# A LoRA feed-forward kernel on one core: loads ahead of x 4 in rows of 32 KB, W in two pairs and three groups of four

## The chip, the cores and the metric

The kernel runs on one core of a Trainium2 chip. The metric is the device time of one execution in microseconds; three runs of the kernel before took 230.62, 230.66 and 231.36 us, median 230.66. The profiled execution, from which all rows here come, took 230.82 us, with a span of 229.0 us from its first to its last instruction.

## The reference

For a batch of 8 (b) with 512 tokens (s) of 2048 features, all in float32:

```python
def cond(x, A, B, ids):            # rank 16, one of 8 adapters for each b
    Bx = einsum('bni,bri->bnr', x, B[ids])
    return einsum('bnr,bor->bno', Bx, A[ids])

def ffn(x, W_org, lora_down, lora_up, lora_keys, Wq):   # 8 experts of rank 64, keys of 128
    base = einsum('bsi,oi->bso', x, W_org)
    q = einsum('bi,ki->bk', x.mean(axis=1), Wq)
    coeffs = softmax(einsum('bk,ek->be', q, lora_keys) / sqrt(128))
    h = einsum('bsi,eir->bser', x, lora_down)
    delta = einsum('be,bser,ero->bso', coeffs, h, lora_up)
    return base + delta

y = x + ffn(cond(x, A, B, ids), W_org, lora_down, lora_up, lora_keys, Wq)
```

What goes into `ffn` has rank 16 for each b, so the kernel multiplies the small matrices first and never forms the 2048 wide input of `ffn`.

## The kernel before

**Work.** The features are cut into C = 16 chunks of 128. All eight adapters' A matrices side by side make 128 columns, so one set of 128x128 weights for each chunk (`a_sb`) serves every adapter. `gq_chunk` (lines 213 to 219) multiplies them with the concatenated down matrices and Wq, `w_chunk` (221 to 231) with W, both summed over the 16 chunks in PSUM; W's sum is P, copied to `p_sb`. `pick_gt_and_wat` and `ka_products` turn the first two sums into small matrices. For each b then: `bx` multiplies x of this b with the adapter's B in four quarters q, `add_quarters` adds them, ScalarE copies the 16x512 result to `xr`; `scores`, a softmax on VectorE and ScalarE and a scaling of the down product follow; `pick_m` (rows of P) and `delta` (the up matrices with the scaled product) give the 16x2048 matrix M of this b; `updates` multiplies M with `xr`, and VectorE's `add_update` (line 448) adds the result from PSUM to x in place, two chunks at a time, eight times for each b. A store then writes x, now y.

**Places in SBUF.** `xs` has four slots of 16 chunks of x (C * S = 32 KB in each partition). x b lives in slot b % 4. Before x 1, 2 and 3 arrive, their slots hold other data: slot 1 the table of B matrices (`b_all`), from which GpSimd copies the eight picked ones; slots 2 and 3 a ring of eight W chunks (`w_ring`), and the end of slot 3 and what lies before it the `gq` matrices. So W chunks of the ring's second half wait for gq products (`gq_used`), later ones for earlier chunks' products (`w_used`), x 1 for GpSimd's copies (`b_picked`), x 2 and x 3 for W products.

**Order.** Each engine's order is written out by hand. All DMAs of data are issued from SyncE (SP), one queue, in the order of the lines from 179 on; a wait in it holds back all behind it. A load is 128 rows, one for each partition. Before, W comes in eight pairs of chunks (rows of 16 KB, `load_w`, line 159), every x in two halves of eight chunks (`load_x`, 165), up in two halves (176), gq in four parts (150). y goes out in halves (`store`, 171); `PIECES` cuts the halves of y 0 and y 7 once more, into quarters of 1 MB. From x 4 on a half's load waits for the store of the half that was in its place (`stored`), and SP alternates between a store and a load, with the load one store behind (`LAG`). In TensorE's order W's chunks, x 0's first products and the first `delta` products are interleaved (main part below); the products of x b + 1 and b + 2 are interleaved with the updates of b.

Of the kernel before, what the change touches and what calls it, by code (L numbers as in the profile page):

```python
# [11 lines left out]
TILE = 32  # L12


def lora_ffn(nc, x, ids, head, b_tab, w_gq, w_main, up, y):
    NB, XH, _, HC, S = x.shape
    C = XH * HC
# [7 lines left out]
    WP, _, WN, O = w_main.shape  # L25
    GP, _, GN, GW = w_gq.shape
    KE = up.shape[1]
# [11 lines left out]
    assert NA * R == P and E == 2 * KE and O == OJ * S and XC == OJ and K == P and GP * GN == C and WP * WN == C  # L39
# [3 lines left out]
    with ctx:  # L43
# [39 lines left out]
        W_PLACE = (0, 1, 2, 3, 0, 2, 1, 3)  # L83
        GQ_FIRST = (0, 4, 10, 16)
        W_FIRST = (None, None, None, None, 0, 2, 1, 3)
# [10 lines left out]
        w_in = [sem(f"w_in{n}") for n in range(WP)]  # L96
        x_in = [[sem(f"x_in{i}_{h}") for h in range(XH)] for i in range(SLOTS)]
        stored = [[sem(f"stored{i}_{h}") for h in range(XH)] for i in range(SLOTS)]
        PIECES = [HQ if b in (0, LAST) else 1 for b in range(NB)]
        b_in = sem("b_in")  # L100
        b_picked = sem("b_picked")
        up_in = [sem(f"up_in{i}") for i in range(2)]
# [41 lines left out]
        def half_in_dram(t, b, h, first=0, end=HC):  # L144
            return t[b, h, :, first:end, :].rearrange("p c t -> p (c t)")

        @block.sync
        def _(sp):
# [4 lines left out]
            def load_w(n):  # L153
                if W_FIRST[n] is not None:
                    sp.wait_ge(w_used, (W_FIRST[n] + 1) * WN)
                elif GQ_FIRST[n]:
                    sp.wait_ge(gq_used, GQ_FIRST[n])
                at = W_PLACE[n] * WN
                sp.dma_start(w_ring[:, at:at + WN, :].rearrange("p n m -> p (n m)"),
                             w_main[n, :, :, :].rearrange("p n m -> p (n m)")).then_inc(w_in[n], 16)  # L160

            def load_x(b, h):
                if b >= SLOTS:
                    sp.wait_ge(stored[b % SLOTS][h], 16 * PIECES[b - SLOTS])
                sp.dma_start(chunks(b, h * HC, HC), half_in_dram(x, b, h)).then_inc(x_in[b % SLOTS][h], 16)  # L165

# [7 lines left out]
            def load_up(i):  # L174
                ks = slice(i * KE // 2, (i + 1) * KE // 2)
                sp.dma_start(up_sb[:, ks, :].rearrange("p k m -> p (k m)"),
                             up[:, ks, :].rearrange("p k m -> p (k m)")).then_inc(up_in[i], 16)
# [365 lines left out]
```

## Time and profile before

| | us |
|---|---|
| median of three runs | 230.66 |
| profiled execution | 230.82 |
| its span | 229.0 |
| TensorE (PE) busy | 204.7 |
| VectorE (DVE) busy | 83.5 |
| ScalarE (ACT) busy | 24.8 |
| bytes moved | 95.65 MB, 418 GB/s over the span |

An engine's busy time is the time in which it had an instruction under way; matmuls overlap, so a busy TensorE isn't one at its peak. The DMA share is the mean busy share of the core's 16 DMA engines; it can read slightly above 1, since neighbouring packets overlap at their ends. A DMA of 2 MB or 1 MB is cut in 128 rows, eight for each DMA engine, and each engine ends its part with a small record that counts towards the semaphore. "To landing" is the time from the start of the issuing instruction to the count of all 16.

### The profile page before, as it was taken

The page shows a single profiled execution, that of the slowest core. Times are in us where ns is not written, and L with a number is a line of the kernel's source. Part 1 is how long each engine was busy: PE and PEld are TensorE (multiplying, and loading weights), DVE is VectorE, ACT ScalarE, POOL GpSimd, SP SyncE. Part 2 cuts the span into 40 slices and gives each one's busy share as a digit, 9 for nine tenths or more (in the row PEclk, how much of TensorE's full clock was granted, in tenths as well). Part 3 has the DMA queues.
Part 4 walks back from the last instruction along what each step waited for, and adds up shares of the span by engine and source line. Part 5 has one row for each costly group of instructions (what it writes and reads, how often), then busy time and mean ns, then how long its engine had stood idle before and what let it go on. Part 6 is the DMA issues. An engine that isn't in the chain of part 4 may idle for free.

```text
span 229.0 us, 2489 instructions
## 1 busy us (share of the span) xinstructions
PE 204.7 (89%) x1088; PEld 70.7 (31%) x1088; DVE 83.5 (36%) x105; ACT 24.8 (11%) x62; POOL 3.0 (1%) x12
## 2 busy tenths in 40 slices
PE   7699999999999999999999999988299879997910
PEld 3255554333444233232232322322012212232300
DVE  1000000000100000288494975935641933594930
ACT  2000110001200000220221202212101200221000
POOL 0000040000000000000000000000000000000000
PEclk9999999999999999999999999999859967999555
DMA  6999999999999999999999999999999999999995
GB/s 237 429 429 436 425 434 418 446 424 426 432 424 424 432 424 426 432 421 425 422 435 412 429 422 435 424 424 429 434 424 418 446 418 438 426 424 441 414 429 222
DMA packets 7498, 95.65 MB, mean 418 GB/s; under 512 B 832, under 2 KB 832, under 8 KB 832
## 3 DMA queue, kind: packets, MB, share of 16 engines
q1 hardware_dynamic: 7488, 95.51, 98.5%
q8 instruction: 8, 0.13, 0.2%
q14 instruction: 2, 0.02, 0.0%
HBM read 61.95 MB, written 33.55 MB: 417 GB/s over the span
## 4 chain that ended last, share of the span: by engine, by line
PE 57%; DMA 33%; DVE 5%; SPq 0%; issue 0%; ACT 0%
PE y_ps L226 25%; DMA out_y<-xs 23%; PE bx_ps L262 7%; PE y_ps L308 7%; PE m_ps L293 7%; DMA xs<-in_x 6%; PE y_ps L218 6%; DVE xs L448 5%; DMA xs<-in_w_gq 3%; PE m_ps L284 2%; PE y_ps L219 2%; PE bx_ps L269 1%; PE y_ps L238 0%; PE m_ps L275 0%; SPq L165 0%
## 5 line engine op out<-in xcount | busy, mean ns | idle before, releaser
L448 DVE TENSOR_TENSOR xs<-y_ps,xs 128x1024 f32<-128x1024 f32 x64 | 75.0, 1218 | 45.4 <-PE y_ps L308 45.3
L226 PE MATMUL y_ps<-xs,head_sb 128*128 128x512 f32 x128 | 57.6, 599 | 0.0
L308 PE MATMUL y_ps<-xr,m_sb 16*128 16x512 f32 x256 | 45.7, 704 | 1.2 <-ACT m_sb L401 0.7
L262 PE MATMUL bx_ps<-xs,b_sb 128*32 128x512 f32 x256 | 33.6, 623 | 8.8 <-DMA xs<-in_x 8.8
L226 PEld LDWEIGHTS y_ps<-xs,head_sb 128*128 128x128 f32 x128 | 23.5, 190 | 31.0 <-issue 30.9
L293 PE MATMUL m_ps<-up_sb,g_scaled 128*16 128x512 f32 x256 | 30.6, 610 | 0.0
L308 PEld LDWEIGHTS y_ps<-xr,m_sb 16*128 16x128 f32 x256 | 14.5, 198 | 30.7 <-DVE xs L448 12.4
L218 PE MATMUL y_ps<-xs,head_sb 128*128 128x512 f32 x32 | 16.5, 596 | 2.2 <-DMA xs<-in_w_gq 2.2
L262 PEld LDWEIGHTS bx_ps<-xs,b_sb 128*32 128x32 f32 x256 | 6.8, 110 | 26.4 <-issue 23.9
L293 PEld LDWEIGHTS m_ps<-up_sb,g_scaled 128*16 128x16 f32 x256 | 6.9, 100 | 23.3 <-issue 20.2
L471 DVE COPY p_sb<-y_ps 128x512 f32<-128x512 f32 x2 | 1.4, 692 | 30.2 <-PE y_ps L226 30.2
L428 DVE TENSOR_REDUCE neg_max<-m_ps 128x1 f32<-128x8 f32 x8 | 1.2, 156 | 29.7 <-PE m_ps L275 29.7
L401 ACT COPY m_sb<-m_ps 128x512 f32<-128x512 f32 x8 | 4.7, 586 | 52.2 <-PE m_ps L293 50.0
L284 PE MATMUL m_ps<-p_sb,pick 128*16 128x512 f32 x64 | 10.1, 709 | 0.0
L385 ACT COPY xq<-bx_ps 128x512 f32<-128x512 f32 x8 | 4.7, 586 | 41.7 <-PE bx_ps L262 41.7
L269 PE MATMUL bx_ps<-xq,head_sb 128*128 128x512 f32 x16 | 8.9, 638 | 0.0
L219 PEld LDWEIGHTS y_ps<-xs,head_sb 128*128 128x128 f32 x32 | 6.1, 190 | 7.6 <-issue 7.6
L460 DVE COPY q_sb<-y_ps 128x128 f32<-128x128 f32 x1 | 0.3, 292 | 20.2 <-PE y_ps L219 20.2
L315 PE MATMUL m_ps<-xq 128*128 128x512 f32 x6 | 5.5, 1087 | 1.5 <-DVE xq L450 1.5
L389 ACT ACTIVATE xr<-bx_ps 128x512 f32<-128x512 f32 x8 | 4.8, 597 | 14.5 <-PE bx_ps L269 14.5
L219 PE MATMUL y_ps<-xs,head_sb 128*128 128x128 f32 x32 | 6.1, 274 | 0.0
L218 PEld LDWEIGHTS y_ps<-xs,head_sb 128*128 128x128 f32 x32 | 4.9, 192 | 3.8 <-issue 3.8
(33 smaller groups left out, 37.6 us busy)
## 6 DMA issues: line engine op xcount, KB each, us to landing
xs<-in_x SPq DMA_DIRECT2D x16, 2048.0 KB, 15.7
out_y<-xs SPq DMA_DIRECT2D x12, 2048.0 KB, 19.1
xs<-in_w_main SPq DMA_DIRECT2D x8, 2048.0 KB, 19.9
out_y<-xs SPq DMA_DIRECT2D x8, 1024.0 KB, 10.4
xs<-in_w_gq SPq DMA_DIRECT2D x4, 1280.0 KB, 11.8
up_sb<-in_up SPq DMA_DIRECT2D x2, 2048.0 KB, 25.1
head_sb<-in_head SPq DMA_DIRECT2D x1, 1104.5 KB, 5.3
xs<-in_b_tab SPq DMA_DIRECT2D x1, 1024.0 KB, 16.4
```

The lines of the kernel that those rows point to most:

```text
L218: nc.tensor.matmul(g_ps, a_sb[:, c, :], gq[:, c, 0:ER], **on)
L219: nc.tensor.matmul(q_ps[:, 0:K], a_sb[:, c, :], gq[:, c, ER:GW], **on).then_inc(gq_used, 1)
L226: mm = nc.tensor.matmul(y_ps[:, j * S:(j + 1) * S], a_sb[:, n, :], w_ring[:, at, j * S:(j + 1) * S], start=(n == 0), stop=(n == C - 1))
L262: mm = nc.tensor.matmul(bx_ps[at:at + TILE, :], b_sb[:, b, c * R:c * R + TILE], chunks(b, c), start=(c < 4), stop=(c >= C - 4))
L269: nc.tensor.matmul(bx_ps[:, :], sum_sb, xq[:, :], start=True, stop=True).then_inc(x_mm, 1)
L284: mm = nc.tensor.matmul(m_ps[TILE * j:TILE * j + R, :], pick[:, b, :], p_sb[:, j * S:(j + 1) * S], start=first, stop=end)
L293: mm = nc.tensor.matmul(m_ps[TILE * j:TILE * j + R, :], g_scaled[:, k, :], up_sb[:, k, j * S:(j + 1) * S], start=first, stop=end)
L308: mm = nc.tensor.matmul(y_ps[:, bank * S:(bank + 1) * S], m_sb[rows, b % 2, i * P:(i + 1) * P], xr[rows, b % 2, :], start=True, stop=True)
L315: nc.tensor.matmul(m_ps[:, :], xq[:, 0:P], xq[:, :], start=True, stop=True)
L385: nc.scalar.copy(xq[:, :], bx_ps[:, :]).then_inc(xq_done, 1)
L389: nc.scalar.activation(xr[:, b % 2, :], bx_ps[:, :], ACT.Copy, accum_out=x_sum[:, :]).then_inc(xr_done, 1)
L448: nc.vector.tensor_tensor(at, y_ps[:, pair:pair + 2 * S], at, ALU.add).then_inc(y_added, 1)
```

## The change

It concerns what SP issues and two places in TensorE's order.

- W comes in five DMAs (`W_PARTS`): chunks 0 and 1, 2 and 3, 4 to 7, 8 to 11, 12 to 15. The groups of four have rows of 32 KB. Chunks lie in the ring in plain order (`n % RING`). Chunks 4 to 7 wait for all 16 gq products; 8 to 11 for four W chunks' products, 12 to 15 for eight.
- x 0 to 3 are loaded whole, in rows of 32 KB (`load_first_x`); x 2 waits for 12 W chunks' products, x 3 for all 16. The up matrices come in one DMA.
- x and y lie as (b, partition, chunk, token) in DRAM, so that a half from x 4 on, and a half of y, is 16 KB out of each 32 KB.
- y 0 and y 7 are stored in halves like the others.
- TensorE multiplies W's chunks 2 to 5 ahead of x 0's first product, and the chunks behind it move accordingly; `delta`'s first product has one wait for up.

SP's order (the DMAs in the program's order, with what each waits for), before:

```order
L159 DMA xs<-in_w_main 128x4096 [waits gq_used]
L184 DMA xs<-in_b_tab 128x2048
L165 DMA xs<-in_x 128x4096
L159 DMA xs<-in_w_main 128x4096 [waits gq_used]
L165 DMA xs<-in_x 128x4096
L159 DMA xs<-in_w_main 128x4096 [waits gq_used]
L159 DMA xs<-in_w_main 128x4096 [waits w_used]
L176 DMA up_sb<-in_up 128x4096
L159 DMA xs<-in_w_main 128x4096 [waits w_used] x2
L176 DMA up_sb<-in_up 128x4096
L159 DMA xs<-in_w_main 128x4096 [waits w_used]
L165 DMA xs<-in_x 128x4096 [waits b_picked]
```

and after, the same stretch and what comes behind it up to the first load of x 4:

```order
L163 DMA xs<-in_w_main 128x4096 [waits gq_used]
L190 DMA xs<-in_b_tab 128x2048
L163 DMA xs<-in_w_main 128x8192 [waits gq_used]
L172 DMA xs<-in_x 128x8192
L163 DMA xs<-in_w_main 128x8192 [waits w_used]
L182 DMA up_sb<-in_up 128x8192
L163 DMA xs<-in_w_main 128x8192 [waits w_used]
L172 DMA xs<-in_x 128x8192 [waits b_picked]
L172 DMA xs<-in_x 128x8192 [waits w_used] x2
L178 DMA out_y<-xs 128x4096 [waits y_added] x2
L169 DMA xs<-in_x 128x4096 [waits stored0_0]
```

x 0 stands behind chunks 4 to 7 instead of half before and half between them, and all of up stands ahead of chunks 12 to 15, where before chunks 12 and 13 stood ahead of up's second half.

TensorE's order from the end of the first W chunks to the first `delta` product and chunk 12 (`y_ps` from `head_sb` are W's chunks, four matmuls each; `bx_ps` x 0's products), before:

```order
L226 MATMUL y_ps<-xs,head_sb 128x512 [waits w_in1]
L226 MATMUL y_ps<-xs,head_sb 128x512 x7
L262 MATMUL bx_ps<-xs,b_sb 32x512 [waits x_in0_0,pad_set,b_picked]
L262 MATMUL bx_ps<-xs,b_sb 32x512 x7
L226 MATMUL y_ps<-xs,head_sb 128x512 [waits w_in2]
L226 MATMUL y_ps<-xs,head_sb 128x512 x7
L262 MATMUL bx_ps<-xs,b_sb 32x512 [waits x_in0_1]
L262 MATMUL bx_ps<-xs,b_sb 32x512 x7
L226 MATMUL y_ps<-xs,head_sb 128x512 [waits w_in3]
```

and after:

```order
L227 MATMUL y_ps<-xs,head_sb 128x512 [waits w_in1]
L227 MATMUL y_ps<-xs,head_sb 128x512 x7
L227 MATMUL y_ps<-xs,head_sb 128x512 [waits w_in2]
L227 MATMUL y_ps<-xs,head_sb 128x512 x7
L266 MATMUL bx_ps<-xs,b_sb 32x512 [waits x_whole0,pad_set,b_picked]
L266 MATMUL bx_ps<-xs,b_sb 32x512 x7
L227 MATMUL y_ps<-xs,head_sb 128x512 x8
L266 MATMUL bx_ps<-xs,b_sb 32x512 x8
L227 MATMUL y_ps<-xs,head_sb 128x512 [waits w_in3]
```

Four W chunks instead of two stand between the last pair of waits and x 0's first product; ahead of `delta`'s first product four chunks stood in a row behind `scores`, now two. The wait before chunk 12 was for a pair (`w_in6`) and is now for the group 12 to 15 (`w_in4` after):

```order
L293 MATMUL m_ps<-up_sb,g_scaled 16x512 [waits g_scaled_done,up_in0]
L293 MATMUL m_ps<-up_sb,g_scaled 16x512 x3
L226 MATMUL y_ps<-xs,head_sb 128x512 [waits w_in6]
L226 MATMUL y_ps<-xs,head_sb 128x512 x3
L293 MATMUL m_ps<-up_sb,g_scaled 16x512 x4
```

```order
L297 MATMUL m_ps<-up_sb,g_scaled 16x512 [waits g_scaled_done,up_in]
L297 MATMUL m_ps<-up_sb,g_scaled 16x512 x3
L227 MATMUL y_ps<-xs,head_sb 128x512 [waits w_in4]
L227 MATMUL y_ps<-xs,head_sb 128x512 x3
L297 MATMUL m_ps<-up_sb,g_scaled 16x512 x4
```

The diff, its host part cut:

```diff
--- before.py
+++ after.py
@@ -10,11 +10,13 @@
 
 P = 128
 TILE = 32
+W_PARTS = ((0, 2), (2, 4), (4, 8), (8, 12), (12, 16))
 
 
 def lora_ffn(nc, x, ids, head, b_tab, w_gq, w_main, up, y):
-    NB, XH, _, HC, S = x.shape
-    C = XH * HC
+    NB, _, C, S = x.shape
+    XH = 2
+    HC = C // XH
     AW = C * P
     XC = 4
     XP = C // XC
@@ -22,8 +24,9 @@
     NA = b_tab.shape[1]
     R = b_tab.shape[2] // C
     HW = head.shape[1]
-    WP, _, WN, O = w_main.shape
+    O = up.shape[2]
     GP, _, GN, GW = w_gq.shape
+    WN = 4
     KE = up.shape[1]
     ER = KE * P
     K = GW - ER
@@ -36,7 +39,7 @@
     PAIRS = 3
     BW = C * R + R
     SCORE_SCALE = 1.0 / (S * float(K) ** 0.5)
-    assert NA * R == P and E == 2 * KE and O == OJ * S and XC == OJ and K == P and GP * GN == C and WP * WN == C
+    assert NA * R == P and E == 2 * KE and O == OJ * S and XC == OJ and K == P and GP * GN == C
     assert C * GW <= (2 * C + 1) * S
 
     ctx = ExitStack()
@@ -80,9 +83,8 @@
         b_all = xs[:, C * S:C * S + NA * C * R]
         w_ring = xs[:, 2 * C * S:2 * C * S + RING * O].rearrange("p (n m) -> p n m", n=RING)
         gq = xs[:, 4 * C * S - C * GW:4 * C * S].rearrange("p (c m) -> p c m", c=C)
-        W_PLACE = (0, 1, 2, 3, 0, 2, 1, 3)
-        GQ_FIRST = (0, 4, 10, 16)
-        W_FIRST = (None, None, None, None, 0, 2, 1, 3)
+        W_GQ = (0, 4, 16)
+        W_BEGIN = {first: i for i, (first, _) in enumerate(W_PARTS)}
         assert C == 16 and GW * 16 == 5 * O
 
         y_ps = ctx.enter_context(nc.psum_tensor("y_ps", [P, 2 * PAIRS * S], F32))
@@ -93,13 +95,14 @@
 
         head_in = sem("head_in")
         gq_in = [sem(f"gq_in{i}") for i in range(GP)]
-        w_in = [sem(f"w_in{n}") for n in range(WP)]
+        w_in = [sem(f"w_in{n}") for n in range(len(W_PARTS))]
         x_in = [[sem(f"x_in{i}_{h}") for h in range(XH)] for i in range(SLOTS)]
+        x_whole = [sem(f"x_whole{i}") for i in range(SLOTS)]
         stored = [[sem(f"stored{i}_{h}") for h in range(XH)] for i in range(SLOTS)]
-        PIECES = [HQ if b in (0, LAST) else 1 for b in range(NB)]
+        PIECES = [1] * NB
         b_in = sem("b_in")
         b_picked = sem("b_picked")
-        up_in = [sem(f"up_in{i}") for i in range(2)]
+        up_in = sem("up_in")
 
         ones_set = sem("ones_set")
         zeros_set = sem("zeros_set")
@@ -142,7 +145,7 @@
             return xs[:, at:at + n * S]
 
         def half_in_dram(t, b, h, first=0, end=HC):
-            return t[b, h, :, first:end, :].rearrange("p c t -> p (c t)")
+            return t[b, :, h * HC + first:h * HC + end, :].rearrange("p c t -> p (c t)")
 
         @block.sync
         def _(sp):
@@ -150,19 +153,23 @@
                 sp.dma_start(gq[:, i * GN:(i + 1) * GN, :].rearrange("p c m -> p (c m)"),
                              w_gq[i, :, :, :].rearrange("p c m -> p (c m)")).then_inc(gq_in[i], 16)
 
-            def load_w(n):
-                if W_FIRST[n] is not None:
-                    sp.wait_ge(w_used, (W_FIRST[n] + 1) * WN)
-                elif GQ_FIRST[n]:
-                    sp.wait_ge(gq_used, GQ_FIRST[n])
-                at = W_PLACE[n] * WN
-                sp.dma_start(w_ring[:, at:at + WN, :].rearrange("p n m -> p (n m)"),
-                             w_main[n, :, :, :].rearrange("p n m -> p (n m)")).then_inc(w_in[n], 16)
+            def load_w(i):
+                first, end = W_PARTS[i]
+                if first >= RING:
+                    sp.wait_ge(w_used, end - RING)
+                elif W_GQ[i]:
+                    sp.wait_ge(gq_used, W_GQ[i])
+                at = first % RING
+                sp.dma_start(w_ring[:, at:at + end - first, :].rearrange("p n m -> p (n m)"),
+                             w_main[P * first * O:P * end * O].rearrange("(p m) -> p m", p=P)).then_inc(w_in[i], 16)
 
             def load_x(b, h):
                 if b >= SLOTS:
                     sp.wait_ge(stored[b % SLOTS][h], 16 * PIECES[b - SLOTS])
                 sp.dma_start(chunks(b, h * HC, HC), half_in_dram(x, b, h)).then_inc(x_in[b % SLOTS][h], 16)
+
+            def load_first_x(b):
+                sp.dma_start(chunks(b, 0, C), x[b, :, :, :].rearrange("p c t -> p (c t)")).then_inc(x_whole[b], 16)
 
             def store(b, h):
                 cs = HC // PIECES[b]
@@ -171,10 +178,9 @@
                     sp.dma_start(half_in_dram(y, b, h, i * cs, (i + 1) * cs),
                                  chunks(b, h * HC + i * cs, cs)).then_inc(stored[b % SLOTS][h], 16)
 
-            def load_up(i):
-                ks = slice(i * KE // 2, (i + 1) * KE // 2)
-                sp.dma_start(up_sb[:, ks, :].rearrange("p k m -> p (k m)"),
-                             up[:, ks, :].rearrange("p k m -> p (k m)")).then_inc(up_in[i], 16)
+            def load_up():
+                sp.dma_start(up_sb[:, :, :].rearrange("p k m -> p (k m)"),
+                             up[:, :, :].rearrange("p k m -> p (k m)")).then_inc(up_in, 16)
 
             sp.dma_start(head_sb[:, :], head).then_inc(head_in, 16)
             for i in range(GP):
@@ -182,22 +188,17 @@
             load_w(0)
             load_w(1)
             sp.dma_start(b_all, b_tab.rearrange("p a m -> p (a m)")).then_inc(b_in, 16)
-            load_x(0, 0)
             load_w(2)
-            load_x(0, 1)
+            load_first_x(0)
             load_w(3)
+            load_up()
             load_w(4)
-            load_up(0)
-            load_w(5)
-            load_w(6)
-            load_up(1)
-            load_w(7)
             sp.wait_ge(b_picked, NB)
-            load_x(1, 0)
-            load_x(1, 1)
-            for n, b, h in ((4, 2, 0), (6, 2, 1), (5, 3, 0), (7, 3, 1)):
-                sp.wait_ge(w_used, (n + 1) * WN)
-                load_x(b, h)
+            load_first_x(1)
+            sp.wait_ge(w_used, C - WN)
+            load_first_x(2)
+            sp.wait_ge(w_used, C)
+            load_first_x(3)
             for n in range(NB * XH):
                 store(n // XH, n % XH)
                 later = n - LAG + SLOTS * XH
@@ -219,9 +220,9 @@
                 nc.tensor.matmul(q_ps[:, 0:K], a_sb[:, c, :], gq[:, c, ER:GW], **on).then_inc(gq_used, 1)
 
             def w_chunk(n):
-                if n % WN == 0:
-                    pe.wait_ge(w_in[n // WN], 16)
-                at = W_PLACE[n // WN] * WN + n % WN
+                if n in W_BEGIN:
+                    pe.wait_ge(w_in[W_BEGIN[n]], 16)
+                at = n % RING
                 for j in range(OJ):
                     mm = nc.tensor.matmul(y_ps[:, j * S:(j + 1) * S], a_sb[:, n, :],
                                           w_ring[:, at, j * S:(j + 1) * S],
@@ -255,8 +256,11 @@
                         pe.wait_ge(pad_set, 1)
                     else:
                         pe.wait_ge(xr_done, b)
-                if q % HQ == 0:
-                    pe.wait_ge(x_in[b % SLOTS][q // HQ], (b // SLOTS + 1) * 16)
+                if b < SLOTS:
+                    if q == 0:
+                        pe.wait_ge(x_whole[b], 16)
+                elif q % HQ == 0:
+                    pe.wait_ge(x_in[b % SLOTS][q // HQ], 16)
                 for c in range(q * XC, (q + 1) * XC):
                     at = c % 4 * TILE
                     mm = nc.tensor.matmul(bx_ps[at:at + TILE, :], b_sb[:, b, c * R:c * R + TILE],
@@ -319,27 +323,26 @@
             pick_gt_and_wat()
             w_chunk(1)
             ka_products()
-            w_chunk(2)
-            w_chunk(3)
+            for n in range(2, 6):
+                w_chunk(n)
             bx(0, 0)
             bx(0, 1)
-            w_chunk(4)
-            w_chunk(5)
+            w_chunk(6)
+            w_chunk(7)
             bx(0, 2)
             bx(0, 3)
-            w_chunk(6)
+            w_chunk(8)
             add_quarters(0)
-            w_chunk(7)
+            w_chunk(9)
             pe.wait_ge(ka_copied, 1)
             scores(0)
-            for n in range(8, 12):
-                w_chunk(n)
-            pe.wait_ge(up_in[0], 16)
+            w_chunk(10)
+            w_chunk(11)
+            pe.wait_ge(up_in, 16)
             delta(0, 0, True, False)
             w_chunk(12)
             delta(0, 1, False, False)
             w_chunk(13)
-            pe.wait_ge(up_in[1], 16)
             delta(0, 2, False, False)
             w_chunk(14)
             delta(0, 3, False, False)
...
+    w_rows = by_quadrant(W.T).reshape(C, P, D).transpose(1, 0, 2)
+
     arrays = {
-        "x": x.reshape(NB, S, XH, C // XH, P).transpose(0, 2, 4, 3, 1),
+        "x": x.reshape(NB, S, C, P).transpose(0, 3, 2, 1),
         "ids": ids.reshape(1, NB),
...
-        "w_main": by_quadrant(W.T).reshape(C // 2, 2, P, D).transpose(0, 2, 1, 3),
+        "w_main": np.concatenate([w_rows[:, first:end].reshape(-1) for first, end in W_PARTS]),
...
-    return y.transpose(0, 4, 1, 3, 2).reshape(NB, S, D)
+    return y.transpose(0, 3, 2, 1).reshape(NB, S, D)
```

## Rows read from the trace of the kernel before

**Rows 1.** The page: TensorE's clock in 40 slices, packets, and the data queue.
```profile
PEclk9999999999999999999999999999859967999555
DMA packets 7498, 95.65 MB, mean 418 GB/s; under 512 B 832, under 2 KB 832, under 8 KB 832
q1 hardware_dynamic: 7488, 95.51, 98.5%
```

**Rows 2.** Waits of TensorE for DMAs: us in total, times, longest.
```profile
PE bx_ps L262 <- DMA xs<-in_x: 8.8, 4, 4.1
PE y_ps L218 <- DMA xs<-in_w_gq: 2.2, 1, 2.2
```

**Rows 3.** Last stretches: length, busy by engine, clock, DMA share, GB/s.
```profile
225.00:226.00 1.00, 0.00 (x0) 0.00 (x0) 0.00 (x0) 0.00 (x0) 0.00 (x0) 0.50 0.68 287
226.00:227.00 1.00, 0.00 (x0) 0.00 (x0) 0.00 (x0) 0.00 (x0) 0.00 (x0) 0.50 0.47 197
227.00:228.00 1.00, 0.00 (x0) 0.00 (x0) 0.00 (x0) 0.00 (x0) 0.00 (x0) 0.50 0.19 82
```

**Rows 4.** Timeline of SP's queue: start, length (merged from first to last), issue.
```profile
0.74 0.38 SPq L179 DMA_DIRECT2D head_sb<-in_head  x1
...
14.15 0.43 SPq L184 DMA_DIRECT2D xs<-in_b_tab  x1
14.62 0.43 SPq L165 DMA_DIRECT2D xs<-in_x  x1
...
26.76 8.31 SPq L159 DMA_DIRECT2D xs<-in_w_main  x2
...
60.99 0.33 SPq L159 DMA_DIRECT2D xs<-in_w_main  x1
...
93.69 0.33 SPq L165 DMA_DIRECT2D xs<-in_x  x1
...
108.20 0.33 SPq L171 DMA_DIRECT2D out_y<-xs  x1
```

**Rows 5.** Landings of the last six issues of rows 4: KB, us to landing.
```profile
xs<-in_b_tab SPq DMA_DIRECT2D x1, 1024.0 KB, 16.4
xs<-in_x SPq DMA_DIRECT2D x1, 2048.0 KB, 22.3
xs<-in_w_main SPq DMA_DIRECT2D x1, 2048.0 KB, 24.8
xs<-in_w_main SPq DMA_DIRECT2D x1, 2048.0 KB, 19.9
xs<-in_x SPq DMA_DIRECT2D x1, 2048.0 KB, 16.6
out_y<-xs SPq DMA_DIRECT2D x1, 1024.0 KB, 11.9
```

**Rows 6.** Chain that ended last, 42 to 94 us: start, us, what.
```profile
42.26 1.85 PE bx_ps L262 x16
...
61.27 13.93 PE y_ps L226 x32
...
76.19 3.63 PE y_ps L226 x8
...
93.65 1.00 PE bx_ps L262 x8
```

**Rows 7.** Stretches at the start of the DMAs, columns as in rows 3.
```profile
1.74:2.00 0.26, 0.26 (x1) 0.21 (x2) 0.00 (x0) 0.26 (x1) 0.00 (x0) 1.00 2.32 306
2.00:2.50 0.50, 0.50 (x2) 0.03 (x1) 0.00 (x0) 0.02 (x1) 0.00 (x0) 1.00 0.54 141
```

**Rows 8.** Timeline of VectorE's adds for y 0 and y 7.
```profile
100.40 3.49 DVE L448 TENSOR_TENSOR xs<-y_ps,xs 128x1024 f32<-128x1024 f32 x3 [0.57 <-PE y_ps L308]
...
210.50 9.16 DVE L448 TENSOR_TENSOR xs<-y_ps,xs 128x1024 f32<-128x1024 f32 x8 [3.19 <-PE y_ps L308]
```

**Rows 9.** Timeline of TensorE: x 7's product and the wait ahead of it.
```profile
184.82 1.76 PE L262 MATMUL bx_ps<-xs,b_sb 128*32 128x512 f32 x8 [2.55 <-DMA xs<-in_x]
```

More of the change, by code:

```diff
@@ L502 @@
     C = D // P
-    XH = 2
     E, _, RE = down.shape
```

## The prediction

> **What bounds the kernel now.** I read the DMA queue's row first: q1 took 98.5% of sixteen DMA engines' span, at 418 GB/s [rows 1]. Then the waits of TensorE: it waits four times for x, 8.8 us together, and otherwise only at the start [rows 2]; the clock row dips behind those waits, in the last third [rows 1]. So late in the kernel TensorE waits for the DMA, and the DMA engines wait for nobody. A load or store that is put into the queue so late that the engines run empty costs what the hole is long, and nothing gives it back later. A delay of TensorE costs only through such a hole.
>
> The sixteen engines don't end together. In the last microseconds their share falls to 0.68, 0.47 and 0.19 [rows 3]: what is missing to 1.00 there adds up to 1.7 us, so the mean engine is done 1.7 us ahead of the last, whose last packet ends near 228 us. Some of that lag is old. b_tab landed at 14.15 + 16.4 = 30.5 us, the load behind it (x 0's first half) at 14.62 + 22.3 = 36.9, 6.4 us for 2 MB, and the three behind that by 26.76 + 24.8 = 51.6, 4.9 each [rows 4, 5]. One engine thus fell 1.5 us behind near 32 us. A landing tells the time of the slowest engine; most are 1.5 to 2 us ahead of it.
>
> **Fewer, longer rows.** The bytes stay. Of rows of 16 KB x 0 to 3 lose 512, W's three groups of four 384, up 128; y 0 and y 7 make 512 rows of 16 KB out of 1024 of 8 KB. That is 1536 rows less, 96 an engine, and 12 DMAs less (52 x 16 are the 832 records under 512 B [rows 1]; 640 will be left). What a merge is worth: y 0's quarters, 4 MB in rows of 8 KB, landed from 93.69 + 16.6 = 110.3 (the load ahead) to 108.20 + 11.9 = 120.1, 4.90 us for 2 MB; six loads in rows of 16 KB took from 60.99 + 19.9 = 80.9 to 110.3, also 4.90 each [rows 4, 5]. With 0.1 us of rounding over 16 merges an engine, a merge saves 0 to 6 ns; 96 save 0 to 0.6 us. No row of 32 KB stands in this trace; should one be no better than two of 16 KB, the 32 merges of y are left, 0 to 0.2 us. With the dropped end records I take 0.4 us, 0.3 of it before 98 us.
>
> A page of the Trainium skill, "DMA: Bandwidth & Descriptors", section "Why small descriptors are slow", gives a fixed cost of about three cycles a packet beside one per 32 bytes. Three in the 515 beats of a 16 KB packet are some 3.6 ns, and the saving 0.35 us: an estimate from that page.
>
> **Strided rows.** x 4 to 7 and the halves of y become rows of 16 KB that lie 32 KB apart in DRAM; they were back to back. The two up loads were already such rows. They stand among the six loads that landed between 51.6 and 80.9, 4.9 each like the others [rows 4, 5]. I take nothing; 1% on these 50 MB would be 1.2 us.
>
> [...]
>
> **The head of the queue.** W's chunks 4 to 7 now wait for the last gq product, 26.76 us. From issue to first bytes takes 1.0 us (head issued at 0.74, first bytes right after 1.74 [rows 4, 7]), so they start at 27.8 if called for. b_tab, landing at 30.5, keeps even the engines ahead busy beyond 28.5. Nothing, with 0.7 us of cover or more; products that end later by more than that would open a hole of the rest.
>
> **TensorE's new waits.** The order of bytes sets every landing, in turns of 4.9 us. Chunks 4 to 7 land two turns before 51.6, at 41.8, and are wanted at 42.26, behind the first four chunks [rows 6]: nothing. x 0 lands whole in the turn that ended at 51.6. TensorE is through chunks 4 and 5 at 42.26 + 6.97 = 49.2 (half of the 13.93 of four chunks), so it waits some 2.2 us. Before, x 0's first product to chunk 12 took 76.19 - 42.26 = 33.9 us [rows 6]; two chunks less stand between now, 27.0. From 51.4 on that gives 78.4 us, where chunk 12 is wanted. Chunks 12 and 13 had a DMA of their own, two turns ahead of the last pair; now they share one with 14 and 15 and land at 80.9, less 0.2 saved. TensorE waits 2.3 us more, and the first wait is swallowed by it: chunk 12 starts at 80.7, not 76.19. From there to the end of chunk 15 is 93.65 - 76.19 = 17.5 us: 98.2, 4.5 us later than before. Behind this wait stands all that TensorE does, and SP, which waits for the last chunk to send x 3.
>
> **The hole.** x 3 is now one load, behind `w_used` 16. Before, its first half was in the queue by then and only the second came at 93.69, ahead of need. What the queue still holds is x 2. It lands two turns before 110.3, at 100.5, less 0.3 saved. Its last packet ends some 0.5 us before the landing, and the engines ahead end 1.5 to 2 us before that: dry at about 98.0. x 3's first bytes come at 98.2 + 1.0 = 99.2. At the kernel's start the queue ran at 141 GB/s from 2.0 to 2.5 us before it came up [rows 7]; that is worth up to 0.6 us, so 99.2 to 99.8. The hole is 1.2 to 1.8 us on most engines and nothing on the two or so that lag. If the kernel's last packet is on an engine that was ahead at 98 us, the end moves by 1.2 to 1.8; if only on one that lagged, by nothing. The spread grew from 1.5 in one engine near 37 us to 1.7 in the mean at the end, so which engine is last changes on the way. I take +1.4 us, bounds 0 and 1.8.
>
> **Stores behind it.** y 0's first half waits for four adds instead of two. The fourth ended at 102.7 (two of the three from 100.40 [rows 8]); 4.5 later is 107.2, bytes 108.2, while x 3 lasts to 99.5 + 9.8 = 109.3. The second half has about half a microsecond of cover by the same sum. y 7's fourth of eight adds (210.50 to 219.66 [rows 8]) ends at 215.1; the 4 MB of y 7 last 9.8 us, so y 6 ends on the last engine at 218.3. Nothing in both; TensorE's waits for x late in the kernel, 8.8 us, swallow its lateness.
>
> **The sum.** -0.4 for rows and records, +1.4 for the hole: +1.0 us on the profiled execution's 230.82 (span 229.0), 231.8. It stands 0.16 above the median of the runs, 230.66, so I forecast **231.7 us**. What a measurement can tell from no change is 0.3%, 0.7 us: 229.97 to 231.35.
>
> **Rivals.**
> *The hole doesn't reach the end* (0.25). The lagging engines lose nothing near 98 us; if they are last at 228 too, or chunk 12 lands a microsecond earlier than I add up, the saving is left: 230.66 - 0.4 = 230.3. For it: engines do lag, by 1.5 us from 37 us on, and the last one is 1.7 behind the mean at the end [rows 3]. Against: in 130 us between, the lag must not have moved to others.
> *Long rows are worth more* (0.08). If a 32 KB row saves 15 ns, 64 such merges an engine give 1.0 us: 229.6. For it: nothing but the direction; against: 8 KB and 16 KB read the same.
> *TensorE's clock halves behind a wait* (0.14). The longest wait for x, 4.1 us, and the one before 184.8, 2.5 us, stood ahead of the two dips of the clock row, to half speed, 1.2 GHz [rows 1, 2, 9]; a dip is worth about a slice and a quarter at half speed (8 and 5, 6 and 7 in tenths, slices of 5.7 us), 7 us, and loses 3.4 us of work. The wait of 2.2 us at the start [rows 2] was followed by full clock. The new ones, 2.2 and 2.3, lie between. Behind the first, chunk 12 is reached at 81.8, 1.1 after its landing: 232.8. Behind the second, x 3 goes out at 101.6 and all engines run dry: 231.7 + 3.4 = 235.1.
> *Strided rows cost 1%* (0.03): 232.9.
> My case holds 0.50, with a range of its own of 231.0 to 232.6.
>
> **Chances.** Faster: 0.06 of the first rival and all of the second, 0.14. Within 0.3%: 0.19 of the first, 0.07 of mine, 0.26. Slower: 0.43 + 0.14 + 0.03 = 0.60. The range of 230.0 to 233.8 leaves out the long rows and the second wait's clock.
>
> **What would show it.** The DMA share dips once, near 98 to 100 us. TensorE waits for x near 49 to 51 and for W near 78 to 81; W's last load lands near 80.7, x 3's goes out near 98.2; no store comes late. I am wrong if chunk 12 isn't waited for, if the share is whole at 99 us, or if it dips and the last packet still ends by 228.

## The result

| | median us | runs |
|---|---|---|
| before, all runs of that comparison | 230.84 | 230.35 to 231.36 (6) |
| changed | 235.9 | 232.88 to 236.69 (6) |

The ratio is 1.0145, with an interval from 1.0105 to 1.0186: the change makes the kernel slower, by 1.5%. (The ratio leaves out two executions near 236.6 that were counted as disturbed; the repetition below shows such times in undisturbed ones.) 231.7 us were forecast, +1.0, in a range up to 233.8. The sign was right, the size was not: the median of all six executions moved by 5 us. The times of the changed kernel fall in two groups, 232.9 and 235.9 to 236.7. The profiled execution took 232.92 us and is of the first. This is the page of the changed kernel, the lines that answer to [rows 1]:

```profile
PEclk9999999997999999999999999999758988998555
DMA  6999999999999999899999999999999999999994
GB/s 244 425 430 435 418 447 431 448 442 414 420 448 442 428 408 442 363 369 391 423 431 363 422 440 415 434 422 434 418 440 417 437 422 437 422 437 425 437 425 207
DMA packets 5770, 95.65 MB, mean 414 GB/s; under 512 B 640, under 2 KB 640, under 8 KB 640
q1 hardware_dynamic: 5760, 95.51, 97.7%
```

Packets and records fell as counted, 1728 less in q1. One slice of the DMA share reads 8, the one from 92 to 98 us; it and its two neighbours move 363 to 391 GB/s. A second low slice, 363 from 121 to 127 us, read 412 before. The clock has a new dip near 52 us. Finer stretches of the same execution (columns as in rows 3):

```profile
96.00:97.00 1.00, 1.00 (x3) 0.38 (x2) 0.59 (x1) 0.14 (x1) 0.00 (x0) 1.00 0.99 426
97.00:98.00 1.00, 1.00 (x3) 0.19 (x1) 0.10 (x1) 0.59 (x1) 0.00 (x0) 1.00 0.23 98
98.00:99.00 1.00, 1.00 (x13) 0.40 (x16) 0.69 (x1) 0.00 (x0) 0.00 (x0) 1.00 0.15 66
99.00:100.00 1.00, 1.00 (x16) 0.28 (x12) 0.00 (x0) 0.00 (x0) 0.00 (x0) 1.00 1.89 524
```

(Packets count in the stretch in which they start, so the share swings around 1 when all engines start together.) This is the forecast hole. Two of the sixteen engines still had packets of x 2 until 99.5 us, as forecast for those that lag; the others had ended theirs by 98.3 and began x 3's from 99.1 on, and the first packet of x 3 took 1.4 to 2.5 us on each engine instead of 1.2. What TensorE waited for, and SP's issue of x 3 at the end of the merged piece, 62.52 + 35.93 - 0.33 = 98.1 us:

```profile
51.48 3.21 PE L266 MATMUL bx_ps<-xs,b_sb 128*32 128x512 f32 x16 [2.18 <-DMA xs<-in_x]
54.62 7.49 PE L227 MATMUL y_ps<-xs,head_sb 128*128 128x512 f32 x16
...
80.55 3.70 PE L227 MATMUL y_ps<-xs,head_sb 128*128 128x512 f32 x8 [0.30 <-DMA xs<-in_w_main]
...
98.02 1.07 PE L266 MATMUL bx_ps<-xs,b_sb 128*32 128x512 f32 x8
```

```profile
26.93 0.33 SPq L163 DMA_DIRECT2D xs<-in_w_main  x1
27.30 0.44 SPq L172 DMA_DIRECT2D xs<-in_x  x1
...
62.15 0.33 SPq L163 DMA_DIRECT2D xs<-in_w_main  x1
62.52 35.93 SPq L172 DMA_DIRECT2D xs<-in_x  x3
107.22 5.76 SPq L178 DMA_DIRECT2D out_y<-xs  x2
116.50 0.34 SPq L169 DMA_DIRECT2D xs<-in_x  x1
```

Their landings (of W's chunks 4 to 7, x 0, W's last four, x 1, x 3, y 0's first half, x 4's first half):

```profile
xs<-in_w_main SPq DMA_DIRECT2D x1, 4096.0 KB, 14.7
xs<-in_x SPq DMA_DIRECT2D x1, 4096.0 KB, 24.0
xs<-in_w_main SPq DMA_DIRECT2D x1, 4096.0 KB, 18.4
xs<-in_x SPq DMA_DIRECT2D x1, 4096.0 KB, 27.7
xs<-in_x SPq DMA_DIRECT2D x1, 4096.0 KB, 13.5
out_y<-xs SPq DMA_DIRECT2D x1, 2048.0 KB, 9.3
xs<-in_x SPq DMA_DIRECT2D x1, 2048.0 KB, 11.4
```

x 3 landed at 98.1 + 13.5 = 111.6 us, 1.3 later than before (110.3 [rows 4, 5]). From chunks 4 to 7 (41.6) to x 1 (90.2) five loads of 4 MB took 48.6 us, 9.72 each, where two of 2 MB took 9.80: the long rows do save, 0.08 us in 4 MB. x 4's first half landed at 127.9, where before it landed at 115.22 + 10.5 = 125.7. So of the 2.1 us between the two profiled executions (232.92 against 230.82) 1.3 were lost when x 3 had landed, and the rest by the landing of x 4's first half, in the second low slice.

### The profile page after: what moved, and what is told of

Same layout as the page of the kernel before. It is cut to its first block, busy times and chain, and to the rows that moved or that the text cites. A ratio compares the mean times of both kernels' runs of the same rounds, so it can differ in the third digit from the quotient of the medians.

```text
span 231.1 us, 2477 instructions
## 1 busy us (share of the span) xinstructions
PE 205.4 (89%) x1088; PEld 71.0 (31%) x1088; DVE 83.5 (36%) x105; ACT 24.8 (11%) x62; POOL 3.0 (1%) x12
## 4 chain that ended last, share of the span: by engine, by line
PE 45%; DMA 44%; DVE 5%; SPq 0%; issue 0%; ACT 0%
DMA xs<-in_x 17%; DMA out_y<-xs 16%; PE y_ps L227 10%; PE y_ps L312 8%; DMA xs<-in_w_main 8%; PE bx_ps L266 8%; PE m_ps L297 7%; PE y_ps L219 6%; DVE xs L451 5%; DMA xs<-in_w_gq 3%; PE m_ps L288 2%; PE y_ps L220 2%; PE bx_ps L273 1%; PE m_ps L279 0%; ACT m_sb L404 0%
## 5 line engine op out<-in xcount | busy, mean ns | idle before, releaser
L266 PE MATMUL bx_ps<-xs,b_sb 128*32 128x512 f32 x256 | 34.2, 634 | 8.2 <-DMA xs<-in_x 8.2
```

The lines of the kernel that those rows point to most:

```text
L266: mm = nc.tensor.matmul(bx_ps[at:at + TILE, :], b_sb[:, b, c * R:c * R + TILE], chunks(b, c), start=(c < 4), stop=(c >= C - 4))
```

## The experiments

All ratios are against the kernel before, with 95% intervals.

### The changed kernel again, for its two groups of times

> The changed kernel once more, to see its two groups of times (232.9 and 235.9 to 236.7) and, if the profile falls into the later group, where the 3 us are. Theory A (clock): in the later group TensorE's clock is at half for longer behind a wait for x 0 or W (6.8 us instead of 3.4, or a second time behind chunk 12's wait), chunk 15 ends near 101 us instead of 98.1, and the hole in the DMA share is 3 us longer; the mean clock in those executions is lower (0.917 against 0.923). Theory B: the hole near 98 us is as long as in the first group, and the 3 us are lost later, where loads and stores start to mix (122 us) or at the end.

Measured: 234.89 us (233.29 to 236.59, 6 runs), ratio 1.0159 (1.0120 to 1.0199). The six times are spread over this range (233.29, 233.62, 234.57, 235.22, 236.57, 236.59), so two separate groups don't show again. The profiled execution took 236.57 us, as late as the latest of the first series. Its DMA and clock columns at the start and near 100 us:

```profile
8.00:15.00 7.00, 5.91 (x10) 3.04 (x11) 0.00 (x0) 0.00 (x0) 0.00 (x0) 0.51 1.01 427
29.00:30.00 1.00, 1.00 (x5) 0.60 (x4) 0.29 (x1) 0.42 (x1) 0.00 (x0) 1.00 0.65 270
...
99.00:100.00 1.00, 1.00 (x4) 0.51 (x3) 0.43 (x1) 0.29 (x1) 0.00 (x0) 1.00 0.16 66
100.00:101.00 1.00, 1.00 (x3) 0.19 (x1) 0.26 (x1) 0.57 (x1) 0.00 (x0) 1.00 0.00 0
101.00:102.00 1.00, 1.00 (x9) 0.27 (x11) 0.69 (x1) 0.01 (x1) 0.00 (x0) 1.00 0.00 0
```

and what its TensorE and SP did:

```profile
9.10 2.05 PE L219 MATMUL y_ps<-xs,head_sb 128*128 128x512 f32 x2 [3.18 <-DMA xs<-in_w_gq]
...
29.57 0.33 SPq L163 DMA_DIRECT2D xs<-in_w_main  x1
...
82.01 5.40 PE L227 MATMUL y_ps<-xs,head_sb 128*128 128x512 f32 x8 [1.98 <-DMA xs<-in_w_main]
...
101.28 0.33 SPq L172 DMA_DIRECT2D xs<-in_x  x1
```

```profile
xs<-in_w_main SPq DMA_DIRECT2D x1, 4096.0 KB, 13.5
xs<-in_x SPq DMA_DIRECT2D x1, 4096.0 KB, 13.5
```

The clock was at half, 1.2 GHz, from 8 to 15 us, behind the wait for the first gq load. The gq products ended 2.6 us later, chunks 4 to 7 went out at 29.57 instead of 26.93, when the queue behind b_tab was just empty (0.65 in the stretch from 29), and landed at 43.1 instead of 41.6: a first hole of 1.5 us. All loads behind are as much later, chunk 12 too; TensorE reached it early enough to wait 1.98 us, and did its 8 matmuls in 5.40 us instead of 3.70, at half clock again. Together chunk 15 ended 3.2 us later, x 3 went out at 101.28 and landed at 114.8, 3.2 later than in the first group. Theory A holds for this execution, in two places: the start, which I had not expected among them, and chunk 12. How often each occurs in the others no trace shows.

### W's last group as two pairs

```diff
-W_PARTS = ((0, 2), (2, 4), (4, 8), (8, 12), (12, 16))
+W_PARTS = ((0, 2), (2, 4), (4, 8), (8, 12), (12, 14), (14, 16))
...
             load_w(4)
+            load_w(5)
```

> W's chunks 12 to 15 in two DMAs of two chunks; all else as in the changed kernel. If the hole comes from chunk 12 having to wait for chunks 14 and 15: chunk 12 lands 4.9 us earlier, near 75.7, TensorE has no wait there, chunk 15 ends near 98.1 - 0.3 in the execution whose clock falls behind x 0 for 3.4 us (so little is gained there), near 96 where it doesn't fall; the hole shrinks from 2 us to between 0 and 2, the group at 236 vanishes. 230.3 to 232.5 us. If instead long rows or the strided layout cost the time, nothing changes: 232.9 and 235.9.

Measured: 234.39 us (233.35 to 234.78, 4 runs), ratio 1.0154 (1.0138 to 1.0169). This is above the 230.3 to 232.5 that were expected. The wait before chunk 12 was gone, chunk 15 ended near 96.4 in spite of a clock dip at the start (10.4 to 14 us, chunks 4 to 7 issued at 28.38). Still, with x 3 issued at 96.44, ahead of the empty queue, the share fell:

```profile
97.00:98.00 1.00, 1.00 (x12) 0.28 (x9) 0.14 (x1) 0.00 (x0) 0.00 (x0) 1.00 0.76 328
98.00:99.00 1.00, 1.00 (x12) 0.13 (x4) 0.00 (x0) 0.59 (x1) 0.00 (x0) 1.00 1.01 328
```

x 3 landed 16.2 us after its issue, at 112.6, later than the 111.6 of the changed kernel. So chunk 12's wait is not the only way to the hole, and a lead of one microsecond doesn't cover it. A closer test is the one on the lead, below.

### x 3 in halves

```diff
-            sp.wait_ge(w_used, C)
-            load_first_x(3)
+            for h in range(XH):
+                sp.wait_ge(w_used, C - 2 + 2 * h)
+                sp.dma_start(chunks(3, h * HC, HC), half_in_dram(x, 3, h)).then_inc(x_whole[3], 16)
...
-                        pe.wait_ge(x_whole[b], 16)
+                        pe.wait_ge(x_whole[b], 32 if b == 3 else 16)
```

> x 3 in two halves, the first behind 14 W chunks' products instead of 16; TensorE as late as in the changed kernel. Theory hole: the first half goes out near 88.9 us (92 in the late group), ahead of need, the DMA share stays whole near 98, and the kernel is at 230.3 to 230.8 us, in all its executions within 1 us, however TensorE's clock runs. Rival, TensorE's lateness itself costs (its stores and x 4 come late): 232.5 to 236 as before the edit.

Measured: 233.57 us (232.93 to 233.76, 4 runs), ratio 1.0106 (1.0089 to 1.0124). The first half went out at 88.71, the second at 97.94 and landed at 109.4, before the 110.3 of the kernel before. The hole of 98 us was closed and the kernel still 2.6 us slower. The trace of 233.55 us shows what came instead:

```profile
112.00:113.00 1.00, 1.00 (x16) 0.23 (x8) 0.43 (x1) 0.00 (x0) 0.00 (x0) 1.00 0.66 279
113.00:114.00 1.00, 1.00 (x13) 0.26 (x8) 0.00 (x0) 0.18 (x1) 0.00 (x0) 1.00 1.11 475
114.00:115.00 1.00, 1.00 (x12) 0.31 (x8) 0.00 (x0) 0.40 (x1) 0.00 (x0) 1.00 0.75 311
...
217.00:218.00 1.00, 1.00 (x8) 0.41 (x4) 1.00 (x2) 0.00 (x0) 0.00 (x0) 0.50 0.46 197
218.00:219.00 1.00, 1.00 (x8) 0.38 (x6) 1.00 (x2) 0.00 (x0) 0.00 (x0) 0.50 0.77 328
```

TensorE was as late as in the changed kernel, and y 0's halves, issued at 107.04 and 112.48, were no longer covered by a late x 3; they landed at 114.3 and 119.8, 5.5 apart instead of 4.9. At the end y 7's first half, out at 217.57, left the engines short as well. The rival was right here: TensorE's lateness costs at the next place that has no cover.

### y in halves, alone

```diff
-        PIECES = [HQ if b in (0, LAST) else 1 for b in range(NB)]
+        PIECES = [1] * NB
```

(in the kernel before)

> The kernel before with y 0 and y 7 in halves, nothing else: 512 rows of 8 KB less (32 merges an engine) and 4 DMAs less. Adds end early enough for the later stores by 1 us or more. Theory merges at 4 to 8 ns: -0.1 to -0.3 us, 230.5 to 230.8, same as before. Rival, the halves start late and leave the engines empty at y 0 or y 7: +0.5 to +2 us.

Measured: 230.73 us (230.29 to 231.20, 10 runs), ratio 0.9990 (0.9979 to 1.0001). With TensorE on time the halves cost nothing. x 4's first half landed at 115.22 + 11.2 = 126.4, 0.7 later than before, but that did not reach the end.

### Five idle-time products at the start

```diff
-            for i in range(3):
+            for i in range(5):
                 nc.tensor.matmul(m_ps[:, :], xq[:, 0:P], xq[:, :], start=True, stop=True)
```

> The changed kernel with five instead of three idle-time products ahead of the gq products, so that TensorE's wait for the first gq load (2.2 to 3.2 us) shrinks to about 1 us. Theory clock at the start: the profile of 236.57 us has TensorE at half clock from 8 to 15 us, behind that wait; the gq products end 2.8 us later, W's chunks 4 to 7 go out at 29.6 instead of 26.9, with b_tab landing at 30.1: a first hole of 1.8 us, and everything behind is as much later. Without the long wait the clock stays up, and the executions above 234 vanish: median 232.9 to 233.6 us instead of 235. Rival, the clock at the start falls whatever the wait is: the two groups stay.

Measured: 235.00 us (233.62 to 236.31, 6 runs), ratio 1.0173 (1.0150 to 1.0196). The expectation fell: the late times stayed. The wait for gq was 1.22 us and the clock full, the first load of the changed group went out at 26.83 and was covered. But the clock then fell behind chunk 12's wait of 2.0 us, in the execution of 236.31:

```profile
80.00:84.00 4.00, 3.63 (x5) 1.60 (x6) 0.00 (x0) 0.00 (x0) 0.00 (x0) 0.58 0.91 393
...
98.00:99.00 1.00, 1.00 (x3) 0.38 (x2) 0.62 (x1) 0.22 (x1) 0.00 (x0) 1.00 0.15 66
99.00:100.00 1.00, 1.00 (x8) 0.17 (x10) 0.36 (x1) 0.37 (x1) 0.00 (x0) 1.00 0.00 0
```

and x 3 went out at 99.64, 1.5 us later than in the first profile. It landed 15.3 us after its issue, at 114.9, which is 3.3 later: fifteen engines were done by 112.0, one took 3 us more. Why that one did is open. This is the place of the prediction's rival of the clock, its second: priced at 235.1, seen at 236.3. Keeping the clock up in one place did not keep it up at the other, and late executions don't need a hole at the start.

### W's chunks 4 to 7 as two pairs

```diff
-W_PARTS = ((0, 2), (2, 4), (4, 8), (8, 12), (12, 16))
+W_PARTS = ((0, 2), (2, 4), (4, 6), (6, 8), (8, 12), (12, 16))
...
-        W_GQ = (0, 4, 16)
+        W_GQ = (0, 4, 10, 16)
```

(and the issue of the second pair behind the first)

> The changed kernel with W's chunks 4 to 7 in two DMAs of two, the first behind ten gq products (20 us) as in the kernel before. Theory first hole: with the queue covered at 30 us the executions above 234 vanish, median 232.6 to 233.4; the hole near 98 us stays at 2 us. Rival (3 us come from elsewhere): two groups as before, median 235.

Measured: 233.16 us (232.27 to 234.93, 6 runs), ratio 1.0114 (1.0082 to 1.0145). Five of six stay below 233.3; one is at 234.9. The median is 1.7 us below that of the changed kernel's second series, as it should be if most late times come from the first hole; but the two intervals overlap, and five more products at the start, which took the first hole away in their profile, left the median at 235. So the share of the first hole isn't settled. x 3 went out at 98.07 in this profile, and the hole there is as in the changed kernel.

### Three covers

Chunks 4 to 7 and 12 to 15 in pairs, x 3 in halves, as in the three diffs above, together.

> All three covers: chunks 4 to 7 in two DMAs, chunks 12 to 15 in two, x 3 in halves; x 0 stays whole, behind chunk 5. If the queue's holes are the whole cost, and TensorE's 2.2 us wait for x 0 makes it at most 2 to 4 us late, so that y 0's first store (107 us before, now 105) is just in time: 230.4 to 231.3 us. If TensorE's lateness still opens a hole at y 0's stores (as the x 3 halves did, with turns of 5.2 and 6.0 us instead of 4.9): 231.5 to 232.5.

Measured: 231.08 us (230.46 to 233.08, 10 runs), ratio 1.0018 (0.9997 to 1.0039). Of the 1.5% nothing is left that could be told from zero, though x 0 whole, its products behind chunk 5, rows of 32 KB elsewhere, the strided rows and y's halves are all still in. The clock was at half for 3.4 us behind the start in its profiled execution, and no stretch of four or six microseconds fell much below a share of 1:

```profile
28.00:34.00 6.00, 6.00 (x24) 3.39 (x23) 0.58 (x2) 1.17 (x2) 2.80 (x8) 1.00 1.02 431
...
104.00:108.00 4.00, 4.00 (x31) 1.43 (x34) 3.96 (x7) 1.45 (x5) 0.00 (x0) 1.00 1.01 422
108.00:112.00 4.00, 4.00 (x44) 1.09 (x40) 2.70 (x4) 0.00 (x0) 0.00 (x0) 1.00 1.01 430
```

A single microsecond says less: the one from 97 to 98 reads 0.46 and 197 GB/s here too, though all sixteen engines had a packet under way, because rows of 32 KB that start together count where they start.

### The lead a load needs

The kernel with three covers, x 3 whole again:

```diff
-            for h in range(XH):
-                sp.wait_ge(w_used, C - 2 + 2 * h)
-                sp.dma_start(chunks(3, h * HC, HC), half_in_dram(x, 3, h)).then_inc(x_whole[3], 16)
+            sp.wait_ge(w_used, C)
+            load_first_x(3)
```

> The kernel with three covers, but x 3 whole again behind all 16 W products. It goes out near 96.3 us; the queue is dry at 98.1 in the mean, 97.7 on the first engine. Theory, one microsecond from issue to first bytes: covered by 0.4 us, nothing lost, 231.0 to 231.3 us as with three covers, x 3's turn 9.8 us. Rival, a load needs some 3 us of lead (with W's last group in pairs it was issued at 96.4, and its turn was 11.1 instead of 9.7): +1.0 to +1.5 us, 232.0 to 232.8, x 3's turn 10.7 to 11.2, the DMA share near 0.75 to 0.9 from 98 to 100 us.

Measured: 232.21 us (231.61 to 233.10, 6 runs), ratio 1.0063 (1.0042 to 1.0084). The time is the rival's. x 3 was issued at 96.14 and landed 15.1 later, at 111.2; with three covers its second half was issued at 96.28 and landed 13.7 later, at 110.0. Nearly the same moment of TensorE, 1.2 us of difference in the DMA:

```profile
97.00:98.00 1.00, 1.00 (x16) 0.30 (x12) 0.00 (x0) 0.00 (x0) 0.00 (x0) 1.00 1.12 426
98.00:99.00 1.00, 1.00 (x12) 0.25 (x8) 0.00 (x0) 0.58 (x1) 0.00 (x0) 1.00 0.60 229
99.00:100.00 1.00, 1.00 (x12) 0.22 (x12) 0.07 (x1) 0.00 (x0) 0.00 (x0) 1.00 0.95 393
```

The queue was still at 426 GB/s from 97 to 98 and fell to 229 in the next microsecond, two to three after the issue. Since single microseconds swing, here are longer stretches, of this kernel and then of the one with three covers:

```profile
94.00:105.00 11.00, 11.00 (x71) 3.19 (x69) 5.89 (x6) 2.97 (x7) 0.00 (x0) 1.00 0.99 407
105.00:111.00 6.00, 6.00 (x56) 1.72 (x58) 5.54 (x9) 0.39 (x3) 0.00 (x0) 1.00 0.98 360
212.00:222.00 10.00, 7.68 (x28) 2.50 (x22) 9.16 (x8) 0.00 (x0) 0.00 (x0) 0.62 0.93 397
```

```profile
94.00:105.00 11.00, 11.00 (x72) 3.31 (x70) 5.75 (x6) 2.97 (x7) 0.00 (x0) 1.00 1.00 425
105.00:111.00 6.00, 6.00 (x54) 1.64 (x54) 5.66 (x9) 0.53 (x3) 0.00 (x0) 1.00 1.02 431
212.00:222.00 10.00, 6.18 (x20) 2.01 (x16) 7.46 (x7) 0.00 (x0) 0.00 (x0) 0.50 1.00 426
```

With each packet's bytes spread over its time, this kernel's queue falls short of 430 GB/s by 0.6 us in the first stretch, 0.8 in the second and 0.7 in the third, the other's by 0.04 or less in each. So the gap behind the issue is there, but it is the smaller part: 0.8 us come nine microseconds later, where y 0's first store (issued at 105.24) meets x 3's long rows, and 0.7 at y 7's first store, with y 7's adds 2 us late (212.26 against 210.30). The edit also changed x 3's rows from 16 to 32 KB, so the 1.1 us of the median can't be put down to the lead alone. Why a load issued 2 us ahead of the empty queue doesn't follow without a gap, the trace doesn't say.

### Long rows only where they are covered

TensorE's order and x 0's halves as in the kernel before; W in eight pairs; rows of 32 KB for up, x 1 and x 2; x 3 in halves; the changed layout in DRAM; y in halves:

```diff
+W_PARTS = ((0, 2), (2, 4), (4, 6), (6, 8), (8, 10), (10, 12), (12, 14), (14, 16))
...
+            load_x(0, 0)
             load_w(2)
+            load_x(0, 1)
             load_w(3)
             load_w(4)
+            load_w(5)
+            load_up()
+            load_w(6)
+            load_w(7)
```

> TensorE's order and x 0's halves as in the kernel before, W in pairs; rows of 32 KB only for up, x 1 and x 2, whose loads are covered; layout of x and y in DRAM, y in halves as in the changed kernel. The long rows alone: 24 merges an engine at 8 ns (from turns of 9.71 us for 4 MB against 9.79 for twice 2 MB) and y's 32 at about 5 give -0.35 us: 230.3 to 230.8 against 230.9 before, no hole in the DMA share. If strided halves cost anything in the long run, 231.3 or more.

Measured: 230.58 us (229.97 to 231.88, 12 runs), ratio 0.9996 (0.9978 to 1.0014). The same with y 0 and y 7 in quarters:

> Long rows for up, x 1 and x 2 only, as before, but y 0 and y 7 in quarters again. If the later stores of halves cost something where loads begin behind stores (turn of x 4's first load 5.8 us behind halves, 5.25 behind quarters), this gains 0.2 to 0.4 us on the halves: 230.2 to 230.4. If the halves only save rows, it loses 0.2: 230.8.

Measured: 230.51 us (230.24 to 231.05, 12 runs), ratio 0.9995 (0.9984 to 1.0007). Halves or quarters make no difference that shows. And with y in halves and five idle-time products:

> The same long rows with y in halves and five idle-time products at the start instead of three. The clock at the start stays up, but the queue is covered either way: same time as with three, 230.4 to 230.8. A clear gain would mean that TensorE's clock in the first 15 us still reaches the end.

Measured: 230.49 us (229.88 to 230.86, 12 runs), ratio 0.9987 (0.9976 to 0.9998). This one is below both kernels, by 0.3 us against the kernel before; the interval just leaves out no change, and among so many kernels one such is little proof.

## Why the prediction was wrong

Two steps failed. The sum had no term for TensorE's clock at the start and behind the new waits, and this put the late executions, and with them the median, above the range. And at the hole the end was taken as a mix of engines that lose 1.8 us and engines that lose nothing, where the end moved by more than either.

**What bounds the kernel.** Right in the main. The time in which the queue had no packets, the span times what q1's share lacks to 100%, was 3.4 us before, 5.3 in the changed kernel's first profile, 8.5 in its second (96.4% of 234.8 us) and 3.4 with three covers (98.5% of 228.9). The spans grew by 2.1 and 5.8 us, such time by 1.9 and 5.1, and where the covers took it away the span was that of the kernel before.

**Fewer, longer rows.** Near in size: 9.72 us for 4 MB against 9.80 is 8 to 10 ns a merge with its share of the end record, a bit over the 0 to 6 ns of the bounds. 0.08 us in each of seven loads of 4 MB is 0.55 us, where 0.3 before 98 us had been taken. In the time of the kernels with covered long rows no saving is clear of noise (0.9996, 0.9978 to 1.0014).

**Strided rows.** Right as far as it shows; the kernels with the changed layout and covered loads take 230.5 to 230.6 us, like the kernel before.

**The head of the queue, and the clock at the start.** Here the first step failed. It said "Nothing, with 0.7 us of cover or more", and beside it that the wait of 2.2 us at the start "was followed by full clock". That was one execution. In others the same wait reads 2.2 to 3.4 us and is followed by 3.4 or 6.8 us at half clock, and the gq products end 1.5 to 3.0 us late. The kernel before doesn't notice, since x 0's first half stood in the queue there: with y in halves alone its chunks went out 3.0 us late (29.71 against 26.76), and the execution took 231.14 us. The changed one has 0.7 us, and in its late profile the loads landed 1.5 us late from here on. The price was in the text (a hole of the rest), the event had no chance in the sum.

**TensorE's new waits.** Right to 0.3 us in x 0's wait, 2.18 (forecast 2.2), W's last landing, 80.5 (80.7), and chunk 15's end, 98.1 (98.2). The second wait was 0.30 instead of 2.3: behind x 0 the clock fell for 3.4 us, TensorE lost 1.7 us of work and reached chunk 12 at 80.25 instead of 78.4; the end was the same, since the landing sets it.

**The hole.** Place and cause were right, and so was its size on the engines ahead: 1.0 us from issue to first bytes held (98.1 to 99.1), and the slow first packets stand for the 0.6 us of a queue coming up. What failed is that the two engines that lag would be last. They had no gap at 99 us and ended x 3 by 109.8, but the last landing of x 3, 111.6, was 1.3 us late all the same: the engine that landed last had been ahead, lost the hole, and in its packets stands one more pause, from 106.0 to 107.0 us, whose cause is open. The bounds of 0 and 1.8 for the end were short by what came later, 0.8 us by the landing of x 4's first half, and +1.4 became +2.1 at the end of the profiled execution, the row saving already in it.

**Stores behind it.** "Nothing in both" was right for gaps in the first profile, but only because x 3 was late, and 0.8 us were lost behind y 0's stores all the same. With x 3 on time, y 0's halves were late (0.66 and 0.75 in their microseconds) and y 7's as well (0.46, 0.77).

**The clock's rival.** Its first price, 232.8, matches the first profile's 232.92 by luck. It had chunk 12 reached 1.1 us after its landing, at 81.8; it was reached ahead of the landing, and the half clock behind x 0 cost nothing. A dip there lasted 3.4 us and took 1.7 us of work, not 7 and 3.4. Its second place was right: behind chunk 12's wait x 3 went out 1.5 us later (99.64), not 3.4 (101.6), and the 236.3 seen against 235.1 includes an engine that was late by itself. 101.28 in the other late profile is 1.5 us of the first hole and 1.7 of this dip. 0.14 was far too low for the two together. Three waits near 2 us stand early in the changed kernel's way (gq, x 0, chunk 12), and in each profiled execution of it and of its variants down to the one on the lead at least one was followed by half clock. With the waits hidden by cover this costs nothing that shows; with cover of 1 us the time depends on which of them it is.

What stays open: x 4's first half landed 0.7 us later behind halves of y 0 than behind quarters, alone and in the changed kernel alike (126.4 and, with x 3's 1.3, 127.9 against 125.7), without a trace of it in the median of the halves alone; how the 5.1 us of the median divide between the start and chunk 12 in executions that weren't profiled; and why one engine lagged by 3 us in the profile with five products.

## What to carry to other kernels

Where the DMA queue is the bound, merging transfers is worth what the saved row overheads are, tenths of a microsecond here, and costs whatever cover it takes away: a merged load starts when its last condition is met and is usable when its last byte is in. Work out for each merged transfer how long the queue still holds work when it is issued. Two microseconds were not enough here, seven were (x 3's second half with three covers), and between them nothing was tried; add what a slower clock may cost the engine that releases it. A wait without consequence in one profiled execution is not a wait without consequence; look at the spread of the runs and at the clock behind each wait of two microseconds before a cover of one is called enough. And before a gap is called the cause, look for a second one further on: an engine that a gap makes late can open the next.

## What the runs showed of the hardware

- TensorE's clock fell to half for 3.4 or 6.8 us at eleven waits of 1.97 to 3.38 us before 85 us in these profiles, and stayed full at seven others of 1.84 to 2.40 us: the same wait differs from execution to execution.
- From the issue of x 3 on an almost empty queue to its first packets took 1.0 us (98.1 to 99.1). It landed 13.5 us after its issue at 98.1 and at 101.28, and 15.3 after the one at 99.64, where 4 MB take 9.72 in a full queue. Issued at 96.14, 2 us before the queue ran dry, it landed 15.1 later, with 0.6 us' worth of bytes missing from 94 to 105 us and 0.8 from 105 to 111.
- Loads in rows of 32 KB are 0.8% faster than pairs of loads in rows of 16 KB (9.72 against 9.80 us for 4 MB). Rows of 16 KB that lie 32 KB apart cost nothing that shows (230.58 us with them against 230.85).
